# Batch blocks instead of embeddings as TensorE's weights in a 1024 x 12500 x 64 product with row sums

## The chip, the cores and the metric

The kernel runs on one core of a Trainium2 chip. The metric is the device time of one launch in microseconds (us); the median of three runs is given for the kernel before.

## The reference

`r_inputs` is a float32 array x of 1024 batch rows by 12500 buckets, `L0_rec_embeddings` a float32 array e of 12500 by 64. The result is 1024 by 64:

```python
out = jnp.matmul(inputs, embeddings)
s = jnp.sum(inputs, axis=-1, keepdims=True)
out = jnp.where(s > 0, out / s, jnp.zeros_like(out))
```

So there is one product with a contraction over 12500 buckets, one sum of each batch row, and a division that is skipped where the sum isn't positive. The input is 54.4 MB, the output 0.26 MB.

## The kernel before

The host packs x transposed and e side by side, so that one row of the packed array holds one bucket: its 1024 batch values and its 64 embedding values, 1088 floats. The contraction is cut into chunks of 128 buckets (97 full chunks and one of 96 rows, the last 12 of them zeros), one bucket to a partition. A tile is what one DMA loads: 22 tiles of 4 chunks (2.228 MB, 17408 B to a partition), then 3 of 2 chunks, 3 of 1 chunk and the last one of 96 rows. `ring` has 9 slots for them, and SyncE (SP) issues all loads on one queue (L121); from the tenth on it waits until TensorE and VectorE have both done with the slot (L118 and L119).

**TensorE (PE).** For each chunk `multiply` (L131 to L137) takes the embeddings (128 x 64) as weights and the batch as the moving operand, in two halves of 512 columns. The halves write to partitions 0 to 63 and 64 to 127 of `acc`, so they use the two column halves of the array. In the trace each float32 matmul of the program stands as two pairs of one weight load and one matmul, so a tile of 4 chunks has 8 matmuls in the program and 16 records. For the row sums `sum_rows` (L139 to L145) has 32 columns of ones as weights and one chunk's batch as moving, in four column groups of the array; of every tile only one chunk is summed this way.

**VectorE (DVE)** adds up the other chunks: `wide_sum` (L182) takes three chunks of each of the first 17 tiles at once, and is passed through `sum_rows` later; `tail_sum` (L193) takes the rest chunk by chunk, and goes through `sum_rows` after the last of them (L160 and L161).

**The end.** After the last tile ScalarE copies `acc` to SBUF (L226), TensorE turns its four blocks (L170, into `flip`), VectorE turns the sums (L200), forms `inverse` (L203) and `positive` (L204), multiplies (L213) and writes `result` under the mask (L218). SP and ScalarE store a half of it each (L125, L228).

The order of the work is written out by hand, engine by engine, and held together by semaphores.

Of the kernel before, what the change touches and what calls it, by code (L numbers as in the profile page):

```python
# [4 lines left out]
P = 128  # L5
CHUNK_TILE = 4
BODY = 22
WIDE = 17
SIZES = [CHUNK_TILE] * BODY + [2] * 3 + [1] * 4
LAST_ROWS = 96  # L10
SLOTS = 9
ROWS_PADDED = P * (sum(SIZES) - 1) + LAST_ROWS


def rec_kernel(nc: bass.Bass, packed: bass.AP, out: bass.AP):
    fp32 = mybir.dt.float32
    u32 = mybir.dt.uint32
    ALU = mybir.AluOpType
    AX = mybir.AxisListType
# [3 lines left out]
    DIM, HALF = 64, 512  # L23
    BATCH = 2 * HALF
    WIDTH = BATCH + DIM
    QUAD = 32
    GROUPS = P // QUAD
    BLOCKS = BATCH // P
    C = CHUNK_TILE
    ADDED = C - 1  # L30
    TILES = len(SIZES)
    LAST = TILES - 1
    FLUSH_AFTER = WIDE + 1

    ctx = ExitStack()
    with ctx:  # L36
# [8 lines left out]

        ring = [sb(f"ring{i}", [P, C, WIDTH]) for i in range(SLOTS)]
        wide_sum = sb("wide_sum", [P, ADDED, BATCH])
        tail_sum = sb("tail_sum", [P, BATCH])
        ones = sb("ones", [P, QUAD])
        ident = sb("ident", [P, P])  # L50
        turned = sb("turned", [P, BLOCKS * QUAD])
        inverse = sb("inverse", [P, BLOCKS])
        positive = sb("positive", [P, BLOCKS], u32)
        acc_sb = sb("acc_sb", [P, HALF])
# [3 lines left out]
        acc = ps("acc", [P, HALF])  # L58
        sum_ps = ps("sum_ps", [P, 512])[:, 0:BLOCKS * QUAD]
        flip = [ps(f"flip{f}", [P, 512])[:, 0:HALF // 2] for f in range(2)]  # L60

        landed = [sem(f"landed{i}") for i in range(SLOTS)]
        multiplied = sem("multiplied")
        wide_added = sem("wide_added")
        tail_added = sem("tail_added")
        ones_ready = sem("ones_ready")
        ident_zeroed = sem("ident_zeroed")
        ident_ready = sem("ident_ready")
        result_zeroed = sem("result_zeroed")
        product_ready = sem("product_ready")  # L70
        sums_ready = sem("sums_ready")
        acc_copied = sem("acc_copied")
        flipped = sem("flipped")
        sums_turned = sem("sums_turned")
# [7 lines left out]
        def slot(n):  # L82
            return ring[n % SLOTS]

        def wait_landed(eng, n):
            eng.wait_ge(landed[n % SLOTS], 16 * (n // SLOTS + 1))  # L86

        def rows_of(n):
            return LAST_ROWS if n == LAST else P

        def summed_by_pe(n):
            if n < BODY:
                return C - 1
            return 1 if n in (BODY + 1, BODY + 2) else None

        def added(n):
            return [c for c in range(SIZES[n]) if c != summed_by_pe(n)] if n != LAST else []


        def wide_count(n):
            return n

        def tail_count(n):
            return sum(len(added(m)) for m in range(WIDE, n + 1)) - 1

        def wait_added(eng, n):
            if n < WIDE:
                eng.wait_ge(wide_added, wide_count(max(n, 1)))  # L110
            else:
                eng.wait_ge(tail_added, tail_count(n))

        @block.sync
        def _(sp):
            for n in range(TILES):
                if n >= SLOTS:
                    sp.wait_ge(multiplied, n - SLOTS + 1)  # L118
                    wait_added(sp, n - SLOTS)  # L119
                at, k, size = P * sum(SIZES[:n]), rows_of(n), SIZES[n]  # L120
                sp.dma_start(slot(n)[0:k, 0:size, :],  # L121
                             packed[at:at + k * size, :].rearrange("(p c) w -> p c w", c=size)
                             ).then_inc(landed[n % SLOTS], 16)
            sp.wait_ge(result_ready, 1)
            sp.dma_start(out[:, 0:HALF // 2], result[:, 0:BLOCKS // 2, :].rearrange("p j d -> p (j d)")  # L125
                         ).then_inc(stored, 16)
            sp.wait_ge(stored, 32)

        @block.tensor
        def _(pe):  # L130
            def multiply(n, c):  # L131
                k = rows_of(n)
                for h in range(2):
                    mm = nc.tensor.matmul(acc[DIM * h:DIM * (h + 1), :], slot(n)[0:k, c, BATCH:WIDTH],  # L134
                                          slot(n)[0:k, c, HALF * h:HALF * (h + 1)],
                                          start=n == 0 and c == 0, stop=n == LAST)
                return mm  # L137

            def sum_rows(x, first=False, last=False):  # L139
                k = x.shape[0]  # L140
                by_group = x.rearrange("p (h u g i) -> p g u h i", h=2, g=GROUPS, i=QUAD)
                for g in range(GROUPS):
                    mm = nc.tensor.matmul(sum_ps[QUAD * g:QUAD * (g + 1), :], ones[0:k], by_group[:, g],  # L143
                                          start=first, stop=last)
                return mm  # L145

            pe.wait_ge(ones_ready, 1)
            for n in range(LAST):
                wait_landed(pe, n)
                for c in range(SIZES[n]):  # L150
                    mm = multiply(n, c)
                c = summed_by_pe(n)
                if c is not None:
                    mm = sum_rows(slot(n)[:, c, 0:BATCH], first=n == 0)
                mm.then_inc(multiplied, 1)
                if n == FLUSH_AFTER:
                    pe.wait_ge(wide_added, wide_count(WIDE - 1))
                    for c in range(ADDED):
                        sum_rows(wide_sum[:, c, :])
            pe.wait_ge(tail_added, tail_count(LAST - 1))  # L160
            sum_rows(tail_sum[:])  # L161
            wait_landed(pe, LAST)
            multiply(LAST, 0).then_inc(product_ready, 1)
            sum_rows(slot(LAST)[0:LAST_ROWS, 0, 0:BATCH], last=True).then_inc(sums_ready, 1)
            pe.wait_ge(ident_ready, 1)
            for f in range(2):
                pe.wait_ge(acc_copied, f + 1)
                for u in range(2):
                    at = P * (2 * f + u)
                    mm = nc.tensor.transpose(flip[f][:, P * u:P * (u + 1)], acc_sb[:, at:at + P], ident[:])  # L170
                mm.then_inc(flipped, 1)

        @block.vector
        def _(dve):
            for n in range(1, WIDE):
                if n == 1:
                    wait_landed(dve, 0)
                else:
                    dve.wait_ge(wide_added, wide_count(n - 1))
                wait_landed(dve, n)  # L180
                before = slot(0)[:, 0:ADDED, 0:BATCH] if n == 1 else wide_sum[:]
                nc.vector.tensor_tensor(wide_sum[:], before, slot(n)[:, 0:ADDED, 0:BATCH],  # L182
                                        ALU.add).then_inc(wide_added, 1)
            done = 0
            for n in range(WIDE, LAST):
                wait_landed(dve, n)
                for c in added(n):
                    if n == WIDE and c == 0:
                        continue
                    if done:  # L190
                        dve.wait_ge(tail_added, done)
                    before = tail_sum[:] if done else slot(WIDE)[:, 0, 0:BATCH]
                    nc.vector.tensor_tensor(tail_sum[:], before, slot(n)[:, c, 0:BATCH],  # L193
                                            ALU.add).then_inc(tail_added, 1)
                    done += 1

            dve.wait_ge(sums_ready, 1)
            nc.vector.transpose(turned[:], sum_ps).then_inc(sums_turned, 1)  # L200
            dve.wait_ge(sums_turned, 1)
            sums = turned[:].rearrange("p (j q) -> p j q", q=QUAD)[:, :, 0]
            nc.vector.reciprocal(inverse[:], sums).then_inc(scale_ready, 1)  # L203
            nc.vector.tensor_scalar(positive[:], sums, 0.0, None, ALU.is_gt).then_inc(scale_ready, 1)  # L204

            def over_block(t, b):
                return t[:, b].unsqueeze(2).broadcast_to((P, BLOCKS // 2, DIM))

            dve.wait_ge(scale_ready, 2)
            parts = [slice(0, BLOCKS // 2), slice(BLOCKS // 2, BLOCKS)]  # L210
            for f, b in enumerate(parts):
# [10 lines left out]
        def _(act):  # L222
            act.wait_ge(product_ready, 1)
            for f in range(2):
                half = slice(HALF // 2 * f, HALF // 2 * (f + 1))
                nc.scalar.copy(acc_sb[:, half], acc[:, half]).then_inc(acc_copied, 1)  # L226
# [34 lines left out]
```

## Time and profile before

| | |
|---|---|
| median of three runs | 141.84 us (141.56 to 141.9) |
| the profiled execution's own time | 141.97 us |
| its span, first to last instruction | 140.2 us |
| granted TensorE clock, mean over the span | 0.993 of full speed |
| TensorE matmul busy | 109.0 us (78%), 628 records |
| TensorE weight load busy | 31.9 us (23%), 628 records |
| VectorE busy | 81.6 us (58%) |
| ScalarE, GpSimd busy | 1.9 us, 1.2 us |
| DMA over the span | 54.81 MB, mean 391 GB/s |

The span is what the profile can be read in; 1.8 us of the execution's own time lie around it. Busy time of one engine overlaps that of the others, and "PE" and "PEld" are the matmuls and the weight loads of the same engine, which also overlap. Idle time of an engine says nothing by itself: what matters is which wait ends last.

### The profile page before, as it was taken

To read this page: it belongs to the slowest core of one execution; us is meant where nothing else is said; L and a number is where in the kernel's file an instruction comes from. 1 tells how busy PE (TensorE), PEld (TensorE's weight loads), DVE (VectorE), ACT (ScalarE), POOL (GpSimd) and SP (SyncE) were. 2 spreads that over 40 slices of the span, in tenths; PEclk is the share of its full clock that TensorE was granted. 3 is DMA by queue.
4 is the path that set the end of the run, shared out by engine and by line. 5 is a ranking of instruction groups with operands and counts; after the bars stand their busy time and mean duration, and the time that the engine had idled before them with its cause. 6 is when DMAs were issued, how large, how long until landed. Compare 5 with 4: busy or idle time off the path is not lost.

```text
span 140.2 us, 1419 instructions
## 1 busy us (share of the span) xinstructions
PE 109.0 (78%) x628; PEld 31.9 (23%) x628; DVE 81.6 (58%) x44; ACT 1.9 (1%) x3; POOL 1.2 (1%) x8
## 2 busy tenths in 40 slices
PE   0019999979779878878878977977979977999880
PEld 0003222312212312312321321321323321232120
DVE  0000747746746846846845945945655955998633
ACT  3000000000000000000000000000000000000010
POOL 3000000000000000000000000000000000000000
PEclk9999999999999999999999999999999999999997
DMA  5999999999999999999999999999999999999302
GB/s 149 407 447 417 432 437 427 442 412 442 417 432 432 422 437 422 417 442 422 427 432 422 442 422 417 437 417 447 417 417 447 412 442 395 420 417 381 93 0 75
DMA packets 4438, 54.81 MB, mean 391 GB/s; under 512 B 496, under 2 KB 752, under 8 KB 1232
## 3 DMA queue, kind: packets, MB, share of 16 engines
q1 hardware_dynamic: 4288, 54.59, 92.7%
q10 hardware_dynamic: 144, 0.13, 0.3%
q8 instruction: 5, 0.08, 0.2%
q14 instruction: 1, 0.01, 0.0%
HBM read 54.45 MB, written 0.26 MB: 390 GB/s over the span
## 4 chain that ended last, share of the span: by engine, by line
DMA 85%; PE 8%; DVE 4%; issue 1%; SPq 0%; DVEq 0%
DMA ring<-in_packed_dram 85%; PE acc L134 6%; DVE wide_sum L182 2%; PE sum_ps L143 2%; DVE tail_sum L193 1%; PE flip L170 0%; DVE scaled L213 0%; DVE result L218 0%; SPq L121 0%; DVEq L36 0%; DVE positive L204 0%; DVEq L86 0%; SPq L110 0%
## 5 line engine op out<-in xcount | busy, mean ns | idle before, releaser
L134 PE MATMUL acc<-ring 128*64 128x512 f32 x392 | 92.7, 614 | 27.1 <-DMA ring<-in_packed_dram 27.1
L182 DVE TENSOR_TENSOR wide_sum<-wide_sum,ring 128x3072 f32<-128x3072 f32 x15 | 50.4, 3358 | 27.6 <-DMA ring<-in_packed_dram 27.6
L134 PEld LDWEIGHTS acc<-ring 128*64 128x64 f32 x392 | 26.6, 140 | 81.9 <-issue 54.0
L193 DVE TENSOR_TENSOR tail_sum<-tail_sum,ring 128x1024 f32<-128x1024 f32 x20 | 24.5, 1225 | 9.6 <-DMA ring<-in_packed_dram 8.9
L143 PE MATMUL sum_ps<-ring,ones 128*32 128x256 f32 (+1 forms) x200 | 16.0, 391 | 0.0
L182 DVE TENSOR_TENSOR wide_sum<-ring 128x3072 f32<-128x3072 f32 x1 | 3.4, 3358 | 15.0 <-DMA ring<-in_packed_dram 15.0
L143 PEld LDWEIGHTS sum_ps<-ring,ones 128*32 128x32 f32 (+1 forms) x200 | 3.9, 108 | 20.3 <-issue 20.3
L226 ACT COPY acc_sb<-acc 128x256 f32<-128x256 f32 x2 | 0.6, 376 | 133.2 <-PE acc L134 133.2
L193 DVE TENSOR_TENSOR tail_sum<-ring 128x1024 f32<-128x1024 f32 x1 | 1.2, 1226 | 1.8 <-DMA ring<-in_packed_dram 1.8
L200 DVE STREAM_TRANSPOSE turned<-sum_ps 128x256 f32<-128x256 f32 x1 | 0.5, 451 | 2.3 <-PE sum_ps L143 2.3
L143 PE MATMUL sum_ps<-wide_sum,ones 128*32 128x256 f32 x24 | 1.5, 379 | 0.0
L226 ACT ACT_TABLE_LOAD x1 | 1.3, 1283 | 0.7 <-PEq L253 0.7
L143 PEld LDWEIGHTS sum_ps<-wide_sum,ones 128*32 128x32 f32 x24 | 0.8, 110 | 0.5
L143 PE MATMUL sum_ps<-tail_sum,ones 128*32 128x256 f32 x8 | 0.6, 391 | 0.2 <-DVE tail_sum L193 0.2
L213 DVE TENSOR_TENSOR scaled<-flip,inverse 128x256 f32<-128x256 f32 x2 | 0.8, 420 | 0.0
L218 DVE COPY_PREDICATED result<-positive,scaled 128x256 f32<-128x256 uint32 x2 | 0.8, 436 | 0.0
L170 PE MATMUL flip<-ident,acc_sb 128*128 128x128 f32 x4 | 0.6, 280 | 0.0
L235 POOL MEMSET result<- 128x512 f32 x1 | 0.5, 528 | 0.0
L170 PEld LDWEIGHTS flip<-ident,acc_sb 128*128 128x128 f32 x4 | 0.4, 142 | 0.5 <-issue 0.4
L143 PEld LDWEIGHTS sum_ps<-tail_sum,ones 128*32 128x32 f32 x8 | 0.2, 108 | 1.1 <-DVE tail_sum L193 1.1
L237 POOL TENSOR_SCALAR_AFFINE_SELECT ident<-ident 128x128 f32<-128x128 f32 x1 | 0.3, 293 | 0.0
L203 DVE RECIPROCAL inverse<-turned 128x8 f32<-128x8 f32 x1 | 0.2, 203 | 0.0
(7 smaller groups left out, 0.8 us busy)
## 6 DMA issues: line engine op xcount, KB each, us to landing
ring<-in_packed_dram SPq DMA_DIRECT2D x22, 2176.0 KB, 42.1
ring<-in_packed_dram SPq DMA_DIRECT2D x3, 1088.0 KB, 37.3
ring<-in_packed_dram SPq DMA_DIRECT2D x3, 544.0 KB, 27.3
ring<-in_packed_dram SPq DMA_DIRECT2D x1, 408.0 KB, 19.8
out_dram<-result SPq DMA_DIRECT2D x1, 128.0 KB, 1.8
out_dram<-result ACTq DMA_DIRECT2D x1, 128.0 KB, 1.8
```

The lines of the kernel that those rows point to most:

```text
L134: mm = nc.tensor.matmul(acc[DIM * h:DIM * (h + 1), :], slot(n)[0:k, c, BATCH:WIDTH], slot(n)[0:k, c, HALF * h:HALF * (h + 1)], start=n == ...
L143: mm = nc.tensor.matmul(sum_ps[QUAD * g:QUAD * (g + 1), :], ones[0:k], by_group[:, g], start=first, stop=last)
L170: mm = nc.tensor.transpose(flip[f][:, P * u:P * (u + 1)], acc_sb[:, at:at + P], ident[:])
L182: nc.vector.tensor_tensor(wide_sum[:], before, slot(n)[:, 0:ADDED, 0:BATCH], ALU.add).then_inc(wide_added, 1)
L193: nc.vector.tensor_tensor(tail_sum[:], before, slot(n)[:, c, 0:BATCH], ALU.add).then_inc(tail_added, 1)
L200: nc.vector.transpose(turned[:], sum_ps).then_inc(sums_turned, 1)
L203: nc.vector.reciprocal(inverse[:], sums).then_inc(scale_ready, 1)
L213: nc.vector.tensor_tensor(scaled[:, b, :], flip[f].rearrange("p (j d) -> p j d", d=DIM), over_block(inverse, b), ALU.mult).then_inc(scaled ...
L218: nc.vector.copy_predicated(result[:, b, :], over_block(positive, b), scaled[:, b, :]).then_inc(result_ready, 1)
L226: nc.scalar.copy(acc_sb[:, half], acc[:, half]).then_inc(acc_copied, 1)
L235: nc.gpsimd.memset(result[:], 0.0).then_inc(result_zeroed, 1)
L237: nc.gpsimd.affine_select(out=ident[:], in_=ident[:], compare_op=ALU.not_equal, fill=1.0, base=0, pattern=[[-1, P]], channel_multiplier=1) ...
```

## The change

The roles of the two operands are exchanged. A block of 128 batch columns of a chunk (128 x 128) is the weights, and the chunk's 64 embedding columns with a column of ones behind them (128 x 65) are moving. So the product of a block comes out with batch on the partitions, and its row sum in column 64. The 8 blocks have a PSUM bank each (`product`). That removes `wide_sum`, `tail_sum`, `sum_rows`, the transposes, the copy on ScalarE and VectorE's transpose. VectorE now copies the embeddings of each tile into a tile `ring_e` that holds the ones already (L169).

The first load is the chunk of 84 buckets (`head_x`), with no padding rows. Then come 21 tiles of 4 chunks through a ring of 3 slots; TensorE runs them in a loop of 7 turns with 3 tiles to a turn (L142 to L148). The last 13 chunks go to a buffer of their own (`last_x`, with no wait for a slot) in 12 pieces: first the 13 chunks of batch blocks 0 to 3 in pieces of 4, 3, 3 and 3 chunks, then those of blocks 4 and 5 in pieces of 5, 4 and 4, then those of blocks 6 and 7 in pieces of 4, 3, 3, 2 and 1. The embeddings of all 13 come with the first piece. When one of these three phases is multiplied, VectorE scales its blocks and SP stores them.

```diff
-SIZES = [CHUNK_TILE] * BODY + [2] * 3 + [1] * 4
-SLOTS = 9
+TURNS = 7
+SLOTS = 3
+BODY = TURNS * SLOTS
+FIRST_ROWS = BUCKETS % P
+GROUP = 13
+PHASES = [(4, [4, 3, 3, 3]), (2, [5, 4, 4]), (2, [4, 3, 3, 2, 1])]
...
-        ring = [sb(f"ring{i}", [P, C, WIDTH]) for i in range(SLOTS)]
+        ring = [sb(f"ring{i}", [P, C * (BATCH + DIM)]) for i in range(SLOTS)]
+        ring_e = [sb(f"ring_e{i}", [P, C, M]) for i in range(SLOTS)]
...
+        product = ps("product", [P, BLOCKS, BANK])
...
         @block.sync
         def _(sp):
+            sp.dma_start(head_x[0:FIRST_ROWS, :], source(head)).then_inc(head_landed, 16)
+            for n in range(BODY):
                 if n >= SLOTS:
                     sp.wait_ge(multiplied, n - SLOTS + 1)
-                    wait_added(sp, n - SLOTS)
...
+                sp.dma_start(ring[n % SLOTS][:], source(body[n])).then_inc(landed[n % SLOTS], 16)
+            for f in range(len(PHASES)):
+                for i, p in enumerate(phase[f]):
+                    at = piece_at(f, i)
+                    sp.dma_start(last_x[:, at:at + p[3]], source(p)).then_inc(phase_landed[f][i], 16)
...
         @block.tensor
         def _(pe):
-            def multiply(n, c):
-                k = rows_of(n)
-                for h in range(2):
-                    mm = nc.tensor.matmul(acc[DIM * h:DIM * (h + 1), :], slot(n)[0:k, c, BATCH:WIDTH],
-                                          slot(n)[0:k, c, HALF * h:HALF * (h + 1)],
-                                          start=n == 0 and c == 0, stop=n == LAST)
+            def multiply(f, x, e, first=False, last=False):
+                for j in range(PHASES[f][0]):
+                    mm = nc.tensor.matmul(product[:, FIRST_BLOCK[f] + j, 0:M], x[:, P * j:P * (j + 1)], e,
                                           start=first, stop=last)
                 return mm
...
+            pe.wait_ge(e_ready, 1)
+            multiply_all(head_x[0:FIRST_ROWS, 0:BATCH], head_e[0:FIRST_ROWS, 0, :], first=True)
+            with pe.Fori(0, TURNS, 1) as turn:
+                for n in range(SLOTS):
+                    pe.wait_ge(e_ready, SLOTS * turn + n + 2)
+                    for c in range(C):
+                        x = ring[n][:, c * BATCH:(c + 1) * BATCH]
+                        mm = multiply_all(x, ring_e[n][:, c, :])
+                    mm.then_inc(multiplied, 1)
+            pe.wait_ge(e_ready, BODY + 2)
+            for f in range(len(PHASES)):
...
+                        mm = multiply(f, last_x[:, at:at + width], last_e[:, c, :], last=c == GROUP - 1)
+                mm.then_inc(product_ready[f], 1)
...
         @block.vector
+            for n in range(BODY):
+                dve.wait_ge(landed[n % SLOTS], 16 * (n // SLOTS + 1))
+                nc.vector.tensor_copy(ring_e[n % SLOTS][:, :, 0:DIM],
+                                      ring[n % SLOTS][:, C * BATCH:C * (BATCH + DIM)]
+                                      .rearrange("p (c d) -> p c d", d=DIM)).then_inc(e_ready, 1)
```

On TensorE the kernel before alternates between the products (`acc`) and the sums (`sum_ps`); here is its end, with the transposes (`flip`). The sizes are those of the output.

```order
L134 MATMUL acc<-ring 64x512 x4
L143 MATMUL sum_ps<-ring,ones 32x256 x4
L134 MATMUL acc<-ring 64x512 x6
L143 MATMUL sum_ps<-tail_sum,ones 32x256 x4
L134 MATMUL acc<-ring 64x512 x2
L143 MATMUL sum_ps<-ring,ones 32x256 x4
L170 MATMUL flip<-ident,acc_sb 128x128 x4
```

The whole of TensorE's program after the change is this, where the rows from L142 to L142 are the loop of 7 turns:

```order
L130 MATMUL product<-head_e,head_x 128x65 x8
L142 UNCONDITIONAL_BRANCH
L142 ISA
L130 MATMUL product<-ring_e,ring 128x65 x32
L144 REGISTER_ALU
L130 MATMUL product<-ring_e,ring 128x65 x32
L144 REGISTER_ALU
L130 MATMUL product<-ring_e,ring 128x65 x32
L142 REGISTER_ALU
L142 COMPARE_AND_BRANCH
L130 MATMUL product<-last_e,last_x 128x65 x104
```

So a tile of 4 chunks has 32 matmuls where it had 8 and 4, each with weights of its own, and behind the last load only the matmuls of its own piece are left.

On SP's queue the loads of the kernel before were these:

```order
L121 DMA ring<-in_packed_dram 128x4352 x22
L121 DMA ring<-in_packed_dram 128x2176 x3
L121 DMA ring<-in_packed_dram 128x1088 x3
L121 DMA ring<-in_packed_dram 96x1088
L125 DMA out_dram<-result 128x256
```

And these are those of the change:

```order
L110 DMA head_x<-in_packed_dram 84x1088
L114 DMA ring<-in_packed_dram 128x4352 x21
L118 DMA last_x<-in_packed_dram 128x2880
L118 DMA last_x<-in_packed_dram 128x1536 x3
L118 DMA last_x<-in_packed_dram 128x1280
L118 DMA last_x<-in_packed_dram 128x1024 x3
L118 DMA last_x<-in_packed_dram 128x768 x2
L118 DMA last_x<-in_packed_dram 128x512
L118 DMA last_x<-in_packed_dram 128x256
L122 DMA out_dram<-result 128x256
L122 DMA out_dram<-result 128x128 x2
```

The bytes are the same but for the 12 rows of padding; the last 7.24 MB come in 12 loads with 1 to 11.5 KB to a partition.

## Rows read from the trace of the kernel before

**Rows 1.** Chain that ended last, in order of time: start us, us, what
```profile
60.88 42.42 DMA ring<-in_packed_dram
...
107.63 24.54 DMA ring<-in_packed_dram
...
132.20 1.24 DVE tail_sum L193
...
134.12 1.01 PE acc L134 x4
135.13 0.57 PE sum_ps L143 x8
135.70 0.64 PE flip L170 x4
...
137.20 0.43 DVE result L218
137.64 0.34 DVEq L36
```

**Rows 2.** Busy time by stretch: A:B, us, engines, PEclk, DMA share, GB/s
```profile
20.20:100.00 79.80, 65.87 (x380) 19.11 (x380) 52.20 (x17) 0.00 (x0) 0.00 (x0) 1.00 1.01 428
...
120.00:127.00 7.00, 7.00 (x46) 1.95 (x40) 6.43 (x7) 0.00 (x0) 0.00 (x0) 1.00 1.01 418
127.00:130.00 3.00, 3.00 (x26) 0.84 (x20) 2.47 (x3) 0.00 (x0) 0.00 (x0) 1.00 1.01 350
```

**Rows 3.** DMA queue (packets, MB, share of 16 engines); issues (KB each, us to landing)
```profile
q8 instruction: 5, 0.08, 0.2%
...
ring<-in_packed_dram SPq DMA_DIRECT2D x1, 408.0 KB, 19.8
```

**Rows 4.** Timeline of one tile on TensorE, from 16.7 us
```profile
16.73 3.65 PE L134 MATMUL acc<-ring 128*64 128x512 f32 x16
17.21 0.14 PEld L134 LDWEIGHTS acc<-ring 128*64 128x64 f32 x2 [0.28 <-issue]
17.64 0.14 PEld L134 LDWEIGHTS acc<-ring 128*64 128x64 f32 x2 [0.29 <-issue]
```

**Rows 5.** L134 in the next tile, 20.6 to 24.5 us: duration ns min/median/max
```profile
L134 PE MATMUL acc<-ring x16: 592/592/643, 20.9 to 23.9; 128*64 128x512 f32 x16
```

**Rows 6.** L143 from 20.2 to 20.8 us: duration ns min/median/max
```profile
L143 PE MATMUL sum_ps<-ring,ones x8: 379/391/403, 20.3 to 20.6; 128*32 128x256 f32 x8
```

**Rows 7.** Groups by shape, weight loads: busy us, mean ns, idle before
```profile
L134 PEld LDWEIGHTS acc<-ring 128*64 128x64 f32 x388 | 26.4, 140 | 81.4 <-issue 53.6 <-DMA ring<-in_packed_dram 27.9
...
L143 PEld LDWEIGHTS sum_ps<-ring,ones 128*32 128x32 f32 x192 | 3.8, 108 | 19.5 <-issue 19.5
...
L170 PEld LDWEIGHTS flip<-ident,acc_sb 128*128 128x128 f32 x4 | 0.4, 142 | 0.5 <-issue 0.4
```

**Rows 8.** Tile flip: duration ns min/median/max, first and last start
```profile
L170 PE MATMUL flip<-ident,acc_sb x4: 272/272/303, 135.7 to 136.1; 128*128 128x128 f32 x4
```

**Rows 9.** Timeline around the transposes, up to 135.72 us, and from 136.04 us
```profile
135.66 0.14 PEld L170 LDWEIGHTS flip<-ident,acc_sb 128*128 128x128 f32 x1 [0.45 <-issue]
135.69 0.30 PE L170 MATMUL flip<-ident,acc_sb 128*128 128x128 f32 x1
...
135.83 0.49 PE L170 MATMUL flip<-ident,acc_sb 128*128 128x128 f32 x3
```

**Rows 10.** Timeline of the start: the first tile on TensorE
```profile
9.90 6.33 PE L134 MATMUL acc<-ring 128*64 128x512 f32 x16 [9.90 <-DMA ring<-in_packed_dram]
```

**Rows 11.** Groups by shape, the last operations on VectorE
```profile
L218 DVE COPY_PREDICATED result<-positive,scaled 128x256 f32<-128x256 uint32 x2 | 0.8, 436 | 0.0
L213 DVE TENSOR_TENSOR scaled<-flip,inverse 128x256 f32<-128x256 f32 x2 | 0.8, 420 | 0.0
...
L203 DVE RECIPROCAL inverse<-turned 128x8 f32<-128x8 f32 x1 | 0.2, 203 | 0.0
...
L204 DVE TENSOR_SCALAR positive<-turned 128x8 uint32<-128x8 f32 x1 | 0.1, 123 | 0.0
```

More of the change, by code:

```diff
@@ L5, with layout, add @@
 P = 128
-CHUNK_TILE = 4
-BODY = 22
-WIDE = 17
-SIZES = [CHUNK_TILE] * BODY + [2] * 3 + [1] * 4
-LAST_ROWS = 96
-SLOTS = 9
-ROWS_PADDED = P * (sum(SIZES) - 1) + LAST_ROWS
+BUCKETS = 12500
+BATCH = 1024
+DIM = 64
+BLOCKS = BATCH // P
+BANK = 512
+CHUNK_TILE = 4
+TURNS = 7
[4 more added lines that the diff above has]
+PHASES = [(4, [4, 3, 3, 3]), (2, [5, 4, 4]), (2, [4, 3, 3, 2, 1])]
+def layout():
+    parts, at = [], 0
+    def add(name, chunks, rows, width):
+        nonlocal at
+        parts.append((name, chunks, rows, width, at))
+        at += rows * width
+    add("head", 1, FIRST_ROWS, BATCH + DIM)
+    for _ in range(BODY):
+        add("body", CHUNK_TILE, P, CHUNK_TILE * (BATCH + DIM))
+    for f, (blocks, pieces) in enumerate(PHASES):
+        for i, c in enumerate(pieces):
+            add(f"phase{f}", c, P, c * blocks * P + (GROUP * DIM if f == 0 and i == 0 else 0))
+    return parts, at
 def rec_kernel(nc: bass.Bass, packed: bass.AP, out: bass.AP):
@@ L18, in rec_kernel @@
     ALU = mybir.AluOpType
[L19 to L28, printed above, removed]
-    C = CHUNK_TILE
[L30 to L33, printed above, removed]
+    M = DIM + 1
+    C = CHUNK_TILE
+    parts, _ = layout()
+    head = parts[0]
+    body = [p for p in parts if p[0] == "body"]
+    phase = [[p for p in parts if p[0] == f"phase{f}"] for f in range(len(PHASES))]
+    FIRST_BLOCK = [sum(b for b, _ in PHASES[:f]) for f in range(len(PHASES))]
     ctx = ExitStack()
@@ L80, in rec_kernel @@
         block = ctx.enter_context(nc.Block())
[L82 to L99, printed above, removed]
@@ L102, in wide_count, with piece_at @@
[L102 to L112, printed above, removed]
+        def piece_at(f, i):
+            if f == 0 and i == 0:
+                return 0
+            before = GROUP * FIRST_BLOCK[f] * P + sum(PHASES[f][1][:i]) * PHASES[f][0] * P
+            return GROUP * DIM + before
@@ L114, in _, with source, blocks_of @@
+        def source(p):
+            _, _, rows, width, at = p
+            return packed[at:at + rows * width].rearrange("(p w) -> p w", w=width)
+        def blocks_of(f):
+            return slice(FIRST_BLOCK[f], FIRST_BLOCK[f] + PHASES[f][0])
         @block.sync
         def _(sp):
-            for n in range(TILES):
+            sp.dma_start(head_x[0:FIRST_ROWS, :], source(head)).then_inc(head_landed, 16)
+            for n in range(BODY):
                 if n >= SLOTS:
                     sp.wait_ge(multiplied, n - SLOTS + 1)
-                    wait_added(sp, n - SLOTS)
[L120 to L123, printed above, removed]
@@ L129, in _ @@
+            for f in range(len(PHASES)):
+                js = blocks_of(f)
+                sp.wait_ge(result_ready, f + 1)
+                sp.dma_start(out[:, js.start * DIM:js.stop * DIM], result[:, js, :].rearrange("p j d -> p (j d)")
+                             ).then_inc(stored, 16)
+            sp.wait_ge(stored, 16 * len(PHASES))
         @block.tensor
         def _(pe):
[L131 to L137 removed]
@@ L139, in sum_rows @@
[L139 to L143, printed above, removed]
+            def multiply(f, x, e, first=False, last=False):
+                for j in range(PHASES[f][0]):
+                    mm = nc.tensor.matmul(product[:, FIRST_BLOCK[f] + j, 0:M], x[:, P * j:P * (j + 1)], e,
@@ L144, in sum_rows @@
                                           start=first, stop=last)
                 return mm
[L147 to L171, printed above, removed]
+            def multiply_all(x, e, first=False):
+                for f in range(len(PHASES)):
+                    js = blocks_of(f)
+                    mm = multiply(f, x[:, js.start * P:js.stop * P], e, first=first)
+                return mm
@@ new lines, in _ @@
+            pe.wait_ge(e_ready, BODY + 2)
+            for f in range(len(PHASES)):
+                width = PHASES[f][0] * P
+                for i in range(len(phase[f])):
+                    pe.wait_ge(phase_landed[f][i], 16)
+                    for k in range(PHASES[f][1][i]):
+                        c = sum(PHASES[f][1][:i]) + k
+                        at = GROUP * DIM + GROUP * FIRST_BLOCK[f] * P + c * width
+                        mm = multiply(f, last_x[:, at:at + width], last_e[:, c, :], last=c == GROUP - 1)
+                mm.then_inc(product_ready[f], 1)
@@ L173, in _ @@
         @block.vector
         def _(dve):
[L175 to L195, printed above, removed]
@@ L199, in _ @@
[L199 to L207, printed above, removed]
@@ L221, in _ @@
-        @block.scalar
[L222 to L226, printed above, removed]
-            act.wait_ge(result_ready, 2)
-            act.dma_start(out[:, HALF // 2:HALF], result[:, BLOCKS // 2:BLOCKS, :].rearrange("p j d -> p (j d)")
-                          ).then_inc(stored, 16)
+            dve.wait_ge(ones_ready, 1)
@@ L231, in _ @@
         @block.gpsimd
         def _(pool):
-            nc.gpsimd.memset(ones[:], 1.0).then_inc(ones_ready, 1)
-            nc.gpsimd.memset(ident[:], 0.0).then_inc(ident_zeroed, 1)
+            nc.gpsimd.memset(head_e[:, :, DIM:M], 1.0)
+            nc.gpsimd.memset(last_e[:, :, DIM:M], 1.0)
+            for i in range(SLOTS):
+                mm = nc.gpsimd.memset(ring_e[i][:, :, DIM:M], 1.0)
+            mm.then_inc(ones_ready, 1)
             nc.gpsimd.memset(result[:], 0.0).then_inc(result_zeroed, 1)
-            pool.wait_ge(ident_zeroed, 1)
@@ L237, in _ @@
-            nc.gpsimd.affine_select(out=ident[:], in_=ident[:], compare_op=ALU.not_equal, fill=1.0, base=0,
-                                    pattern=[[-1, P]], channel_multiplier=1).then_inc(ident_ready, 1)
 def kernel(**inputs):
@@ L248, with chunked @@
     emb = _np.asarray(inputs["L0_rec_embeddings"])
-    packed = _np.zeros((ROWS_PADDED, x.shape[0] + emb.shape[1]), dtype=x.dtype)
-    packed[:x.shape[1], :x.shape[0]] = x.T
-    packed[:x.shape[1], x.shape[0]:] = emb
+    parts, total = layout()
+    packed = _np.zeros(total, dtype=x.dtype)
+    def chunked(a, k, rows, chunks):
+        return a[k:k + rows * chunks].reshape(chunks, rows, -1).transpose(1, 0, 2)
+    k = 0
+    for name, chunks, rows, width, at in parts:
+        to = packed[at:at + rows * width].reshape(rows, width)
+        if name in ("head", "body"):
+            to[:, :chunks * BATCH] = chunked(x.T, k, rows, chunks).reshape(rows, -1)
+            to[:, chunks * BATCH:] = chunked(emb, k, rows, chunks).reshape(rows, -1)
+            k += rows * chunks
+    xs, es = chunked(x.T, k, P, GROUP), chunked(emb, k, P, GROUP)
+    first = 0
+    for f, (blocks, pieces) in enumerate(PHASES):
+        c0 = 0
+        for name, chunks, rows, width, at in [p for p in parts if p[0] == f"phase{f}"]:
+            to = packed[at:at + rows * width].reshape(rows, width)
+            e_width = GROUP * DIM if f == 0 and c0 == 0 else 0
+            to[:, :e_width] = es.reshape(rows, -1)[:, :e_width]
+            to[:, e_width:] = xs[:, c0:c0 + chunks, first * P:(first + blocks) * P].reshape(rows, -1)
+            c0 += chunks
+        first += blocks
     nc = _bacc.Bacc("TRN2", target_bir_lowering=False, num_devices=1)
```

68 lines of the change are left out of this document (32 added, 36 removed).

## The prediction

> **What bounds the kernel now.** I read the chain that ended last first [rows 1]. Its long pieces are all loads (two of them stand in the rows). Nothing is computed on the path until 132.2 us; behind the last loads stand 8.0 us, to the end at 140.2. Next, the stretches [rows 2]: from 20 to 100 us the DMA share is full at 428 GB/s, while TensorE is busy in 65.9 of 79.8 us and VectorE in 52.2. So a tile of 2.228 MB takes 2.228/428 = 5.21 us to load, and this is the pace of the kernel. Near the end the rate falls to 418, where the loads are of smaller rows, and to 350, where the queue runs out. The last load (408 KB) was issued at 113.1 us and landed 19.8 us later [rows 3], at 132.9 us; so 7.3 us of the span come after the last byte.
>
> The change leaves the bytes as they are. It can gain only in those 7.3 us, and it can lose whatever TensorE needs beyond 5.21 us for a tile. This second point decides the sign.
>
> **TensorE, the term that decides.** Each of the 98 chunks has 8 matmuls in place of 2 (and of the sums), each of them two records in the trace: 98 x 8 x 2 = 1568 pairs of a weight load and a matmul, 64 to a tile. The load sets the limit at 5.21/64 = 81 ns a pair.
>
> The moving side of a pair: in the steady part of a tile the pairs come 0.43 us apart for 512 columns (the loads at 17.21 and 17.64) [rows 4], 0.83 ns a column. The two column halves of the array work at once there. 65 columns make 54 ns. The loads lie under the matmuls in these rows: the next ones start with the matmul before them, and add nothing to the 0.43.
>
> The weight side is 128 columns, in the whole array. The first matmul of a tile lasts 643 ns where the others last 592 [rows 5]: it waits 51 ns for a load of 64 columns. With 32 columns it is 403 against 379 [rows 6], 24 ns. That is 0.8 ns a column, as are the 32 ns between the mean durations of 140 and 108 [rows 7]. By this law, from 580 loads, 128 columns take about 107 ns. But no such load used the whole array. The four that did, those of the transposes, last 142 ns [rows 7], hardly more than those of 64 columns; the first matmul waits 303 - 272 = 31 ns [rows 8] and starts 31 ns after its load [rows 9], so the load took 62 ns. Their matmuls come (0.49 - 0.27)/2 = 0.11 us apart [rows 9], which 128 moving columns at 0.83 ns explain by themselves.
>
> So a pair costs 62 ns at the low end, by the row with exactly the shape of the change's weights, and 107 to 109 ns at the high end, by the rows that are ordinary float32 matmuls. The limit of 81 lies between the two. **I take 62 ns**, as its row is the only one whose weights fill the whole array, like the change's; but it is near to even. Then a tile takes 64 x 0.062 = 4.0 us, inside 5.21, and all pairs 97 us. TensorE's two old kinds of work are gone, 109 us of busy time.
>
> The Trainium skill, TensorE: Matmul & The Clock Gate, section "LDWEIGHTS (loading the stationary operand)", says that a weight load takes its number of columns divided by 1.2, in ns. That would be 107 ns for the change's loads, agrees with the rows of 32 and 64 columns, and not with the 62 ns of the transposes; by it the sum would be that of the first rival below.
>
> **What else changes in the body, hidden if the pair costs 62 ns.**
> - VectorE copies 256 elements a partition for each tile. No row shows it; the multiply of 256 elements, 420 ns [rows 11], bounds it from above, and it delays TensorE but not the loads.
> - The ring has 3 slots. A slot is free some 0.4 + 4.0 us after its landing and two tiles, 10.4 us, are queued behind it, so the next load is issued 6 us ahead of need. With more than 81 ns a pair this cover is used up, but then TensorE is the bound anyway.
> - The loop jumps back 6 times, over 96 matmuls. No row shows a jump. At least it is nothing; at most I take 2 us, as the instruction queue has 5 packets with 0.2% of 16 engines' 140.2 us, 0.9 us each [rows 3]. Per turn 3 x (5.21 - 4.0) = 3.6 us of slack cover it.
> - The first tile is slow now, 6.33 us against 3.65 [rows 10, 4]: TensorE had done nothing before it and begins at half the later pace, that of 1.2 GHz. The same start costs the change some 3 us, which the slack of 1.2 us a tile takes back within three tiles.
>
> **The last loads.** The last 7.24 MB come in 12 loads with rows of 1 to 11.5 KB; the kernel before had rows of 17.4, 8.7 and 4.4 KB there. At best nothing changes. At worst all of it runs at the 350 GB/s of the last full stretch [rows 2], where only 1.98 MB of small rows do so now: 5.26 MB x (1/350 - 1/428) = +2.7 us. Nearest is the stretch at 418: 7.24 MB x (1/418 - 1/428) = 0.4 us, and with the head of 84 rows, which don't fill 16 engines evenly, I take +0.7. The last landing moves from 132.9 to 133.6 us.
>
> **Behind the last byte.** Removed: the add (1.24), the sums through TensorE, the last chunk (1.01), its sums (0.57), the transposes (0.64) [rows 1], VectorE's transpose. Left: two matmuls, four pairs, 0.04 + 4 x 0.062 + 0.2 of drain = 0.5 us; `inverse` and `positive`, 0.20 + 0.12; the multiply and the masked copy with 128 elements instead of 256, at most 0.42 and 0.44 [rows 11], I take 0.3 each; 0.1 of gaps. Then the store and the close, as now: from the end of the last masked copy at 137.64 + 0.34 = 137.98 [rows 1] to 140.2, 2.2 us. Sum 3.7 us instead of 7.3. The stores of the first six blocks are queued behind all loads and cost nothing.
>
> **Sum.** Span 133.6 + 3.7 = 137.3 us, against 140.2. With the 1.8 us around the span the profiled execution would be at 139.1; it lies 0.1 above the median of the runs, so I forecast **139.0 us**, 2.0% faster. This case's own range is 138.0 to 141.8 us (the last loads from 0 to +2.7, and 0.3 either way in the chain at the end).
>
> **Rivals.**
> 1. **TensorE becomes the bound (slower).** If the whole array loads at 0.83 ns a column, a pair costs 107 to 109 ns whatever the matmul beside it: 7.0 us a tile. The first tile landed by 9.9 us [rows 10]; with the head ahead of it (0.37 MB, 0.9 us) and the copy TensorE starts it at 11.1. Then 97 x 16 x 0.109 = 169.2 us, 2.7 for the slow start [rows 10, 4], and 3.4 behind the last matmul: span 186.5, time **188 us** (182 with 107 ns and no slow start). It decides from 81 ns on. For it speak 580 ordinary loads; against it the four of the full shape, which may be loaded in another way because they are transposes. Chance 0.38.
> 2. **Fast loads, but not under the matmul.** 62 + 54 = 116 ns a pair, 199 us. Against it: 0.43 us steps with the loads inside [rows 4]. With slow loads too it would be 161 ns and about 269 us. A clock that falls back to 1.2 GHz because the array rests a quarter of the time gives 124 ns, some 210 us; against it, the clock stays at 2.4 GHz through 80 us with TensorE busy 83% [rows 2]. All these together 0.05.
> 3. **The gain is eaten.** Jumps of more than 3.6 us, a pair of 81 to 85 ns, or small rows at the end that load at 350 GB/s or less: 140.8 to 146 us. Chance 0.05, a third of it within 0.3% of the kernel before.
>
> **How the numbers follow.** My case has 0.52, of which 0.01 or so reaches the time of before. 0.3%, 0.4 us, is what a measurement of this kernel can tell from no change. Faster 0.50, same 0.03, slower 0.47. Cases of both signs hold most of the chance, so the range runs from my case's low end to the end of the first rival: 138.0 to 190 us; outside lie the slower ones of rival 2 and some of the low side.
>
> **What would show it.** Right: L130's weight loads 55 to 65 ns apart and lasting about 142 ns, TensorE waiting at each tile for VectorE's copy and through it for the load, DMA at 425 GB/s to 130 us, the last landing near 133.6 and 3.7 us behind it. Wrong: loads that last about 187 ns (142 and 53 more) and come 107 ns apart, SP waiting for `multiplied` before each load, a DMA rate near 320 GB/s. In between, a gap of microseconds on TensorE every third tile would be the jump.

## The result and the profile after

The changed kernel takes **345.85 us** (median of 4 runs, 345.78 to 345.99) against 141.87: a ratio of 2.438, 95% interval 2.432 to 2.444. It is slower by 204 us, beyond the far end of the range. All medians and ratios below are of undisturbed executions: the last group of runs also had one of the kernel before at 227.68 us and, of the two versions with halves, 142.47, 338.22 and 142.76 us, which are left out and not explained.

The first lines of the profile's page of the changed kernel (busy us, share of the span, instructions):

```profile
span 344.0 us, 3281 instructions
...
PE 335.0 (97%) x1568; PEld 334.7 (97%) x1568; DVE 10.1 (3%) x35; POOL 0.9 (0%) x10
...
PE   4899999999999999999999999999999999999996
PEld 4899999999999999999999999999999999999996
...
DMA  8935517336246154272461551633619960000000
```

TensorE (PE for its matmuls, PEld for its weight loads) is busy from end to end and DMA no longer is. The page of the kernel before has a line PEclk under these; this one has none, and that will matter.

The chain that ended last (start us, us, what), which answers to [rows 1]:

```profile
9.36 0.02 issue
9.38 0.30 DVE ring_e L169
9.69 0.04 issue
9.73 331.37 PE product L130 x1552
341.10 0.02 issue
341.13 0.17 DVE inverse L181
341.30 0.07 DVE positive L182
341.36 0.02 issue
341.38 0.30 DVE scaled L184
341.69 0.02 issue
341.71 0.30 DVE result L188
```

One piece is 96% of the span: 1552 matmuls with no gap, 331.37/1552 = 213.5 ns each. The end behind the last matmul is 344.0 - 341.1 = 2.9 us, a little less than the 3.2 us that the prediction had there. The waits (us in total, times, longest) say the same from the other side, VectorE's for the loads first, then SP's own for a free slot:

```profile
DVE ring_e L169 <- DMA ring<-in_packed_dram: 254.1, 21, 14.0
```

```profile
SPq L114 <- PE product L130: 247.4, 18, 21.1
```

SP holds back all 18 loads that need a slot for 247 us, until TensorE is done with one; the loads land late because they are issued late.

The groups by shape (busy us, mean ns, idle before), which answer to [rows 7]:

```profile
L130 PE MATMUL product<-ring_e,ring 128*128 128x65 f32 x1344 | 287.0, 418 | 1.6 <-DVE ring_e L169 1.6
L130 PEld LDWEIGHTS product<-ring_e,ring 128*128 128x128 f32 x1344 | 286.8, 333 | 1.8 <-DVE ring_e L169 1.8
```

A weight load lasts 333 ns, where I had looked for 142 (right) or about 187 (wrong).

And the stretch from 100 to 200 us (us, PE, PEld, DVE, POOL, PEclk, DMA share, GB/s):

```profile
100.00:200.00 100.00, 100.00 (x471) 100.00 (x471) 2.35 (x8) 0.00 (x0) 1.00 0.42 156
```

471 pairs in 100 us are 212 ns a pair (213.3 from start to start), and the column of the granted clock reads 1.00, full speed. So either a pair costs 512 cycles of 2.4 GHz, or the column is wrong and it costs 256 cycles of 1.2 GHz. 256 is twice the 128 columns of the weights.

### The profile page after: what moved, and what is told of

The parts are those of the page before. It is cut to its first block, busy times and chain, and to the rows that moved or that the text cites. A ratio compares the mean times of both kernels' runs of the same rounds, so it can differ in the third digit from the quotient of the medians.

```text
span 344.0 us, 3281 instructions
## 1 busy us (share of the span) xinstructions
PE 335.0 (97%) x1568; PEld 334.7 (97%) x1568; DVE 10.1 (3%) x35; POOL 0.9 (0%) x10
## 4 chain that ended last, share of the span: by engine, by line
PE 96%; DMA 2%; DVE 0%; SPq 0%; issue 0%
PE product L130 96%; DMA ring<-in_packed_dram 2%; SPq L110 0%; DVE ring_e L169 0%; DVE result L188 0%; DVE scaled L184 0%; DVE inverse L181 0%; DVE positive L182 0%
## 5 line engine op out<-in xcount | busy, mean ns | idle before, releaser
L130 PE MATMUL product<-ring_e,ring 128*128 128x65 f32 x1344 | 287.0, 418 | 1.6 <-DVE ring_e L169 1.6
L130 PEld LDWEIGHTS product<-ring_e,ring 128*128 128x128 f32 x1344 | 286.8, 333 | 1.8 <-DVE ring_e L169 1.8
L130 PE MATMUL product<-last_e,last_x 128*128 128x65 f32 x208 | 44.6, 418 | 0.0
L130 PEld LDWEIGHTS product<-last_e,last_x 128*128 128x128 f32 x208 | 44.5, 333 | 0.0
L169 DVE COPY ring_e<-ring 128x256 f32<-128x256 f32 x21 | 6.2, 294 | 254.1 <-DMA ring<-in_packed_dram 254.1
L130 PE MATMUL product<-head_e,head_x 84*128 84x65 f32 x16 | 3.7, 421 | 4.5 <-DVE head_e L165 4.5
L130 PEld LDWEIGHTS product<-head_e,head_x 84*128 84x128 f32 x16 | 3.5, 330 | 4.5 <-DVE head_e L165 4.5
L173 DVE COPY last_e<-last_x 128x832 f32<-128x832 f32 x1 | 1.0, 1020 | 3.1 <-DMA last_x<-in_packed_dram 3.1
L188 DVE COPY_PREDICATED result<-positive,scaled 128x128 f32<-128x128 uint32 (+1 forms) x3 | 1.1, 351 | 0.1
L184 DVE TENSOR_TENSOR scaled<-product,inverse 128x128 f32<-128x128 f32 (+1 forms) x3 | 1.0, 336 | 0.1
```

The costliest lines, as they stand in the source:

```text
L130: mm = nc.tensor.matmul(product[:, FIRST_BLOCK[f] + j, 0:M], x[:, P * j:P * (j + 1)], e, start=first, stop=last)
L169: nc.vector.tensor_copy(ring_e[n % SLOTS][:, :, 0:DIM], ring[n % SLOTS][:, C * BATCH:C * (BATCH + DIM)] .rearrange("p (c d) -> p c d", d=D ...
L173: nc.vector.tensor_copy(last_e[:, :, 0:DIM], last_x[:, 0:GROUP * DIM].rearrange("p (c d) -> p c d", d=DIM)).then_inc(e_ready, 1)
L184: nc.vector.tensor_tensor(scaled[:, js, :], products, inverse[:, js].unsqueeze(2).broadcast_to((P, count, DIM)), ALU.mult).then_inc(scaled ...
L188: nc.vector.copy_predicated(result[:, js, :], positive[:, js].unsqueeze(2).broadcast_to((P, count, DIM)), scaled[:, js, :]).then_inc(resul ...
```

## The experiments

Two theories stood after the result. **A**: a pair lasts as long as its weight load, 2 cycles a column; the matmul lies under it; and the clock was at 1.2 GHz all the time. **B**: load and matmul run one after the other, 128 + 130 = 258 cycles at 1.2 GHz. Both give about 214 ns. (A row counts a pair that begins before a stretch or ends behind it, so the paces below are from start to start.)

### The moving side: 33, 129, 512 and 97 columns

With 33 columns in place of 65 in all pairs but those of the first load, the first 32 of the embeddings left out:

```diff
-    mm = nc.tensor.matmul(product[:, FIRST_BLOCK[f] + j, 0:M], x[:, P * j:P * (j + 1)], e,
+    lo = 0 if first else M - 33
+    mm = nc.tensor.matmul(product[:, FIRST_BLOCK[f] + j, lo:M], x[:, P * j:P * (j + 1)], e[:, lo:M],
```

> The changed kernel with 33 moving columns instead of 65 in all pairs but those of the first load (embedding columns 0 to 31 are left out of the product there). Theory A: a pair lasts as long as its weight load, 128 columns at 2 cycles each, 256 cycles of a 1.2 GHz clock = 213 ns, and the matmul lies under it; then nothing changes: 213 ns a pair, 346 us. Theory B: load and matmul run one after the other, 128 cycles and 2 x 65 = 130 cycles, 258 cycles at 1.2 GHz; then 66 + 128 = 194 cycles, 162 ns a pair, about 266 us.

Measured: 346.34 us, and from 100 to 120 us (us, PE, PEld, DVE, POOL, PEclk, DMA share, GB/s)

```profile
100.00:120.00 20.00, 20.00 (x96) 20.00 (x95) 0.59 (x2) 0.00 (x0) 1.00 0.30 111
```

That is 213 ns a pair again. Half of the moving columns cost what all of them do. B is out.

The other way, more columns of ones behind the embeddings:

```diff
-    M = DIM + 1
+    M = DIM + 65
```

> The changed kernel with 129 moving columns (the 64 embeddings and 65 columns of ones; all results as before). Theory A: the matmul streams 258 cycles beside a load of 256. With the clock still at 1.2 GHz 215 ns a pair, 348 us; if the fuller array brings the clock to 2.4 GHz, 107.5 ns a pair and 11 + 167 + 3 + 2 = about 184 us, so twice the moving columns in half the time. Theory B: 386 cycles a pair, 322 ns and about 515 us at 1.2 GHz, 161 ns and about 266 us at 2.4.

Measured: **190.72 us**. Twice the moving work in 55% of the time. From 100 to 120 us (columns as above):

```profile
100.00:120.00 20.00, 20.00 (x182) 20.00 (x181) 0.59 (x2) 0.00 (x0) 1.00 0.84 319
```

182 pairs in 20 us, 112 ns a pair. A load lasts 192 ns now (duration ns min/median/max, 59 to 64 us):

```profile
L130 PE MATMUL product<-ring_e,ring x38: 272/275/276, 59.8 to 63.9; 128*128 128x129 f32 x38
L130 PEld LDWEIGHTS product<-ring_e,ring x37: 189/192/193, 59.9 to 63.9; 128*128 128x128 f32 x37
```

The same load is shorter by 141 ns and the pace nearly twice as fast. That points to the clock, and this page does have its line PEclk; whether it is the clock is tested further down. But 258 cycles of matmul and 256 of load are too near to tell which sets the 112 ns. Hence `M = 512` and `M = DIM + 33`:

> The changed kernel with 512 moving columns (448 of them ones; results as before). The clock should be at 2.4 GHz as in the kernel before, whose matmuls have 512 columns. Theory A: the load lies under the matmul, 1024 cycles = 427 ns a pair, 1568 x 0.427 = 670, about 685 us in all, and the loads start 2 ns behind the matmul before them, as in the kernel before. Theory B: 1152 cycles, 480 ns a pair, about 765 us, and the loads start when the matmul before them has streamed.

Measured: 697.39 us, and (100 to 120 us)

```profile
100.00:120.00 20.00, 20.00 (x48) 8.77 (x47) 0.29 (x1) 0.00 (x0) 1.00 0.31 111
```

48 pairs in 20 us, 429 ns a pair, as the 0.43 us of [rows 4]: the matmul's 1024 cycles (427 ns at 2.4 GHz) and little more. The time is 12 us above what I had expected. The whole array loads under its own matmuls as its halves do, so rival 2 of the prediction, loads beside and not under the matmul, is out.

> The changed kernel with 97 moving columns (33 of ones). With 129 columns load and matmul have nearly the same length, 256 and 258 cycles, so the 111 ns there don't tell which of them sets the pace. Theory A: if the clock rises, a pair is 107 to 110 ns though the matmul streams only 81, and the time is 185 to 190 us; if it doesn't, 213 ns and 346 us. A pair paced by its matmul at the raised clock would be 83 ns, 146 us.

Measured: 191.33 us, and from 100 to 120 us

```profile
100.00:120.00 20.00, 20.00 (x181) 20.00 (x181) 0.89 (x3) 0.00 (x0) 1.00 0.88 329
```

The matmul streams 194 cycles, 81 ns, and the pair costs 112: at the higher clock too it is the load that sets the pace.

### The weights: 64 columns in one half, or in both

> The changed kernel with weights of 64 columns in place of 128, in one column half of the array, in all pairs but those of the first load and of the last chunk; batch columns 64 to 127 of each block are left out of the sums there. Theory A: load 128 cycles beside a matmul of 130, so the array streams nearly all the time and the clock rises: 54 to 57 ns a pair, a tile in 3.6 us, bound by the loads from memory, 140 us. If the clock stayed low 108 ns a pair and 187 us. If column tiling as such and not the width made the halves fast, 64 columns in one half alone would still cost 107 ns or more.

```diff
-    mm = nc.tensor.matmul(product[:, FIRST_BLOCK[f] + j, 0:M], x[:, P * j:P * (j + 1)], e,
+    w = P if first or last else 64
+    mm = nc.tensor.matmul(product[0:w, FIRST_BLOCK[f] + j, 0:M], x[:, P * j:P * j + w], e,
```

Measured: 138.36 us, with half of the batch columns of most chunks left out. Same number of pairs, same moving columns, and TensorE waits for the loads again, 24.8 us through VectorE's copy:

```profile
L131 PE MATMUL product<-ring_e,ring 128*64 128x65 f32 x1344 | 86.4, 228 | 24.8 <-DVE ring_e L170 24.8
```

The width of the weights is what costs, not the exchange of the operands as such. In this run the clock fell once, at 21.8 us, when TensorE had stood still for 1.9 us, and came back at 25.2 us:

```profile
22.00:23.00 1.00, 1.00 (x12) 1.00 (x11) 0.00 (x0) 0.00 (x0) 0.50 0.89 383
27.00:28.00 1.00, 1.00 (x21) 1.00 (x19) 0.00 (x0) 0.00 (x0) 1.00 1.01 435
```

Here the column of the granted clock says it directly: at 0.50, which is 1.2 GHz, a pair of 64 weights columns costs 108 ns, at 1.00 it costs 58.

The whole work in that form, both column halves of the array in turn:

```diff
-    mm = nc.tensor.matmul(product[:, FIRST_BLOCK[f] + j, 0:M], x[:, P * j:P * (j + 1)], e,
-                          start=first, stop=last)
+    for h in range(0, P, 64):
+        mm = nc.tensor.matmul(product[h:h + 64, FIRST_BLOCK[f] + j, 0:M],
+                              x[:, P * j + h:P * j + h + 64], e, start=first, stop=last)
```

> The changed kernel with each block of 128 weights columns cut into two of 64, one for each column half of the array (all results as before, twice the matmuls). Theory A: both halves load at once, 64 columns at 2 cycles = 128 cycles, under 130 cycles of matmul: 54 ns for two pairs at 2.4 GHz, a tile of 64 double pairs in 3.5 us, less than the 5.2 us of its DMA, so 139 us as I first forecast; if the clock stays at 1.2 GHz 108 ns, 6.9 us a tile and 187 us. Theory B: 130 + 64 = 194 cycles for two pairs: 81 ns at 2.4 GHz and about 143 us, or 162 ns at 1.2 GHz and about 268 us.

Measured: **140.37 us** (ten runs, 139.82 to 141.76) against 141.92, ratio 0.9925 (0.9885 to 0.9964). A loop over two halves takes 205 us off the change and puts it about 1% below the kernel before. Two things are in this gain: the narrower loads, and a clock that rises, which by the runs below is worth some 155 us. From 40 to 100 us:

```profile
40.00:100.00 60.00, 45.08 (x1462) 43.42 (x1460) 3.53 (x12) 0.00 (x0) 1.00 1.01 431
```

TensorE is busy for 45 of 60 us and DMA for all of them. While it works, two pairs, one for each half, take 58 ns, what one pair of 64 weights columns took alone: the halves load side by side.

### The clock: the same pair at two paces

The turns written out instead of the loop (`for turn in range(TURNS)` in place of `with pe.Fori(0, TURNS, 1) as turn`):

> The changed kernel with its 7 turns written out instead of the loop. Theory A: 213 ns a pair as before, 346 us, within 1 us. Rival (the loop, its jumps or its waits against a register cost the time): faster by tens of us.

Measured: 346.73 us, 0.9 us more than with the loop. The loop costs nothing.

129 columns in the first load and in one tile of three, 65 in the others (with `M = DIM + 65` and the slice of the last chunks cut back to 65):

```diff
-    mm = multiply_all(x, ring_e[n][:, c, :])
+    mm = multiply_all(x, ring_e[n][:, c, 0:M if n == 0 else DIM + 1])
```

> The changed kernel with 129 moving columns in the first tile of every turn of the loop, and the 65 of the change in the two others and at the end. Theory A (a pair is its load of 256 cycles, and the clock hangs on what the array does): the clock rises in or behind the first tile with 129 columns; pairs of 65 columns that run while it is up are 107 to 110 ns apart, and 213 again once it has fallen; so the same instruction is seen at both paces, and the time lies between 190 and 346 us. Rival C (the 213 ns are a cost of a pair with few moving columns, and not of the clock): every pair of 65 columns is 213 ns apart, wherever it stands, every one of 129 near 112; then 7 x 64 x 0.112 + the rest at 0.213 = 50 + 239 = 289 + 15, about 304 us.

Measured: 190.64 us, the same as with 129 columns everywhere. A stretch of 65-column pairs and the next one of 129 (us, PE, PEld, ...):

```profile
27.00:33.00 6.00, 6.00 (x56) 6.00 (x55) 0.29 (x1) 0.00 (x0) 1.00 0.88 313
34.50:40.50 6.00, 6.00 (x56) 6.00 (x55) 0.29 (x1) 0.00 (x0) 1.00 0.92 337
```

56 pairs in 6 us in both, 112 ns a pair. Rival C, a cost of pairs with few moving columns and not of the clock, is out. And the pairs of 65 columns did not bring the clock down again, for two tiles in each turn, nor in the last 13 chunks. I had not expected that; so the next two, with the turns written out, ask whether one wide tile is enough.

```diff
+    wide = turn == 0 and n == 0
-    mm = multiply_all(x, ring_e[n][:, c, :])
+    mm = multiply_all(x, ring_e[n][:, c, 0:M if wide else DIM + 1])
```

> The changed kernel with its turns written out, and 129 moving columns in the first tile of the first turn alone; all the rest has the 65 columns of the change. Written out without those columns it took 346.7 us. If the clock, once raised, is held by pairs of 65 columns, all pairs from the second tile on are 111 ns apart and the time is about 190 us: one tile of wider matmuls takes 156 us off the kernel. If it falls back, 346 us less the little while it was up.

Measured: 190.18 us. 80 wider pairs of 1568, 16 of the first load and 64 of the first tile, take 156.6 us off the kernel of 346.73. The first load's 16 pairs are wide in the next run too, and the clock did not rise behind them there.

> As the run with 129 moving columns in one tile alone, but in the first tile of the fourth turn (the tenth of 21) instead of the very first. If the pair of 65 columns has two paces by the clock alone: 9 tiles at 213 ns a pair (123 us), one tile of 129 columns in which the clock rises (10 to 14 us), and the 912 pairs behind it at 111.7 ns (102 us): about 10 + 123 + 12 + 102 + 5 = 250 us, with both paces in one trace. If the early rise in the other run was owed to the start of the kernel and not to the wider matmuls, 346 us.

Measured, with `turn == 3`: 247.89 us. Four stretches of this one trace:

```profile
100.00:120.00 20.00, 20.00 (x96) 20.00 (x95) 0.59 (x2) 0.00 (x0) 1.00 0.31 112
128.00:138.00 10.00, 10.00 (x61) 10.00 (x61) 0.29 (x1) 0.00 (x0) 1.00 0.40 139
138.00:140.00 2.00, 2.00 (x20) 2.00 (x19) 0.00 (x0) 0.00 (x0) 1.00 0.99 426
140.00:160.00 20.00, 20.00 (x182) 20.00 (x181) 0.88 (x3) 0.00 (x0) 1.00 0.79 285
```

The same instruction, 65 columns on 128 columns of weights: 96 in 20 us before the wide tile, 182 in 20 us behind it. Their load durations (min/median/max), from 100 to 110 and from 170 to 180 us:

```profile
L130 PEld LDWEIGHTS product<-ring_e,ring x48: 333/333/333, 99.8 to 109.8; 128*128 128x128 f32 x48
```

```profile
L130 PEld LDWEIGHTS product<-ring_e,ring x92: 192/192/192, 169.8 to 180.0; 128*128 128x128 f32 x92
```

The clock column reads 1.00 in all four stretches, at 213 ns a pair as at 112. It shows the changes that the profiler recorded, and full speed ahead of the first of them. In this trace the first record is at 135.2 us, inside the wide tile, and grants full speed; from there on the pairs are fast. In the runs with 97 or 129 columns from the first load on, and in those with halves, it stands at 14.1 to 17.9 us. The changed kernel, the one with 33 columns and the one without the loop have no record, so there the column shows nothing. The first tile of the kernel before is the same case, 6.33 us [rows 10] under a column that reads 1.00:

```profile
9.90:20.20 10.30, 10.30 (x40) 3.09 (x40) 3.36 (x1) 0.00 (x0) 0.00 (x0) 1.00 1.00 431
```

### Where the rest of the gain went

The version with halves should have come out at my 139.0 us. Its chain at the end:

```profile
127.98 2.41 PE product L131 x76
130.39 1.78 issue
132.17 3.16 PE product L131 x100
135.33 0.02 issue
```

The last load (128 KB) was issued at 117.3 us and landed 15.5 us later, at 132.8:

```profile
last_x<-in_packed_dram SPq DMA_DIRECT2D x1, 128.0 KB, 15.5
```

TensorE ends 2.5 us behind it; it had stood still for 1.78 us before, waiting for nothing that the profile shows. Then follow 3.0 us to the end. Fewer written-out instructions behind the loop:

```diff
-CHUNK_TILE = 4
-TURNS = 7
+CHUNK_TILE = 5
+TURNS = 6
-GROUP = 13
+GROUP = 7
-PHASES = [(4, [4, 3, 3, 3]), (2, [5, 4, 4]), (2, [4, 3, 3, 2, 1])]
+PHASES = [(4, [2, 2, 3]), (2, [4, 3]), (2, [3, 2, 1, 1])]
```

> The same with 6 turns of 3 tiles of 5 chunks, and a written-out end of 7 chunks instead of 13 (pieces 2, 2, 3 for blocks 0 to 3, then 4, 3, then 3, 2, 1, 1), so that 448 and not 832 instructions of matmul and load stand behind the loop. In the run of the halves TensorE stood still for 1.2 and 1.8 us in that end, waiting for nothing but its own instructions, and finished 2.5 us behind the last landing. If those stalls are instructions being fetched, there is about one less: 138.5 to 139.5 us. If the longer loop body (960 instructions instead of 768) no longer stays on the chip's side and is fetched anew each turn, stalls in every turn, 141 us or more.

Measured: **139.20 us** (138.93 to 139.73), ratio 0.9820 (0.9788 to 0.9852), beside the longer one once more on the same chip:

> The kernel with two weights blocks of 64 columns once more, with more rounds, beside the next one on the same chip: 140.4 us against 141.9 before, a ratio near 0.990.

Measured: 140.03 us (139.78 to 141.60), ratio 0.9896 (0.9847 to 0.9945). The shorter version gains 0.8 us on it, and all of its runs that count lie below all of the longer one's. In the shorter version the last stretch has no stall:

```profile
125.99 8.26 PE product L131 x283
134.25 0.02 issue
```

TensorE ends 1.1 us earlier, at 134.25. The stalls that are left (5.0 us in all, against 5.1) lie before 32 us, where the loads cover them. That the stalls are instruction fetches is argued, not shown. For it speaks that a 16 KB packet of the instruction queue ends 1.3 to 1.6 us before TensorE goes on, at each of the four stalls of the longer version and the three of the shorter one, though other such packets end with no stall behind them. Against it, the change also cut the loads differently, and they ended sooner, near 131.1 us. TensorE then works without a gap through its last tile and the seven chunks behind it:

```profile
122.81 11.45 PE product L131 x384
```

So in the shorter version its own pace sets the end, 3.2 us behind the last landing, where the prediction had 0.5.

## Why the prediction was wrong, point by point

- **The bound of the kernel before**, the pace of its loads, was read rightly, and so was the condition for the change: 81 ns a pair. The halves at 58 ns for two pairs run at DMA's pace, the whole blocks at 112 and more don't.
- **"I take 62 ns" is the step that failed.** With loads of 128 columns for ordinary float32 matmuls a pair takes 112 ns at 2.4 GHz, near the 107 to 109 ns that the 580 ordinary loads of [rows 5 to 7] gave. The four loads of the transposes, whose shape I preferred, are of another kind: 142 ns in [rows 7], where loads of the same shape last 192 in the runs at 2.4 GHz. A sign of it stood in the rows: the four transposes of the program are four records, where each other matmul of the program is two. The number of rows and the kind of operation should have outweighed the shape.
- **The Trainium skill's rule** in "LDWEIGHTS (loading the stationary operand)" of TensorE: Matmul & The Clock Gate gives 107 ns. The runs at 2.4 GHz agree within 5 ns, with 112 ns a pair; in the changed kernel itself it was 213.
- **The slow start was the second miss, and the larger one in us.** I let TensorE begin at half pace and rise as in [rows 10]. There the matmuls had 512 moving columns; here they have 65 on weights of 128, and the clock never rose in 344 us. This made 213 ns of 112. The sum of the first rival, with its mechanism right, was 188 us; the runs in which the clock rose gave 190.2 to 191.3. So that term was sized well for 2.4 GHz, and the other 155 us are the clock. The signs named for being wrong came in the runs at 2.4 GHz (loads of 192 ns, 112 ns apart, 319 GB/s); in the change they were 333 ns, 213 ns and 156 GB/s.
- **I named a clock at 1.2 GHz, but priced it wrongly**: 124 ns in rival 2, the fast load doubled, with a chance that it shared within 0.05. A slow load at the slow clock was not among the cases, though both its parts were.
- **The copy** on VectorE lasts 294 ns where 420 was the upper bound; the **loop** costs nothing (346.73 without it, 345.85 with it); **rival 2** (loads not under the matmul) is excluded by 0.43 us a pair with 512 columns, and by 112 ns with 129 as with 65.
- **The end**: 2.9 to 3.1 us behind TensorE's last matmul, where 3.2 were forecast, and a last landing at 132.8 us instead of 133.6 in the version with halves. The gain there is real: about 2% when TensorE keeps up, as in the 139.20 us of the shorter version. In the change it is hidden behind 200 us of TensorE.
- **Three figures of the working are off**, without a part in the miss: 140 and 108 ns for 64 and 32 columns are 1.0 ns a column and not 0.8; the small rows at the end of the kernel before are 2.09 MB and not 1.98; and the far end of the case's own range adds up to 141.3 us and not 141.8, as the 0.7 us for the last loads is in the 139.0 already. The 0.2 us of drain stands on no row.

## What to carry to other kernels

Count weight loads as well as moving columns: where each matmul has its own weights, a float32 pair costs the longer of the two, about 0.83 ns a weights column or a moving column at 2.4 GHz and 2 to 5 ns more (58 ns for 64 weights columns, 112 for 128, 429 for 512 moving ones). With a moving side as short as 65 columns, split the weights over the two column halves of the array, which load side by side. And before pricing a new pattern on TensorE at the clock of the old one, ask whether it can raise the clock at all; price the slow clock as a case of its own, for every term.

## What the runs showed of the hardware that I had not expected

- **The clock depended on what ran before.** Pairs of 65 moving on 128 weights columns left it at 1.2 GHz for a whole run (213 ns) and held it at 2.4 GHz for the rest of a run once it had risen in a single tile of 129 (112 ns): 346.73, 190.18 and 247.89 us with no wide tile, with the first and with the tenth. Columns of ones that no result needs, in one tile, took 156 us off.
- **The column of the granted clock can read 1.00 over a stretch at half speed**, where the profiler recorded no change up to then. The durations tell: a load of 128 columns lasts 333 ns at 1.2 GHz and 192 at 2.4, and in the one run whose record has a fall the pace halved with the column (108 ns at 0.50, 58 at 1.00).
- **The loads of transposes are faster** than those of ordinary float32 matmuls of the same shape, 142 against 192 ns. Why is open; no run here tried it.
